# Attention with a woven feed-forward: gate tiles, an exponential, a bias, an up tile and a normalising step moved

## The chip, the cores and the metric

The kernel runs on one core of a Trainium2 chip. The metric is the device time of one execution in microseconds (us). The granted clock of TensorE is given as a share of its full speed; 1.00 is 2.4 GHz and 0.50 is 1.2 GHz.

## The reference

Four layers run one after the other over 8 sequences of 512 tokens with 128 channels: a state-space layer, a stack of six local-attention layers with feed-forward, a second state-space layer, and a mixture of experts, each with a residual and a layer norm. The change lies in the second one, whose core is:

```python
def ffn_layer(x, g, bln, W1, b1, W2, b2):
    mu = x.mean(-1, keepdims=True)
    var = ((x - mu) ** 2).mean(-1, keepdims=True)
    xn = (x - mu) / jnp.sqrt(var + 1e-05) * g + bln
    hg = xn @ W1 + b1
    a, gate = jnp.split(hg, 2, -1)
    return a * jax.nn.gelu(gate, approximate=False) @ W2 + b2

for i in range(DEPTH):          # 6
    x = attn_layer(shift_tokens(x), Wqkv[i], q_scale[i], k_scale[i], Wo[i]) + x
    x = ffn_layer(shift_tokens(x), ln_g[i], ln_b[i], W1[i], b1[i], W2[i], b2[i]) + x
```

The attention layer has 16 heads of 64: it projects to queries, keys and values, divides queries and keys by their norm, rotates them, takes the softmax of the scores in blocks of queries that each look at their own block and the one before, mixes the values and projects the result.

## The kernel before

Channels lie on the partitions, tokens on the free axis. The attention phase (`local_attention_phase`, from line 664) makes 48 passes, one for each of 6 layers and 8 sequences. A pass has 8 slots (h = 0 to 7). The work is a pipeline over slots and passes, written out by hand: each engine has its own program with its own `body`, and the programs meet only in semaphores (`wait_ge` and `then_inc`). An engine runs its list in order, so an instruction that waits holds back all that stand behind it.

In slot h of pass `it`, TensorE projects one tile of queries or keys into two banks (`project`), computes the scores of head pair h-3 in two halves (`scores`), transposes the probabilities of pair h-4 (`turn`), and mixes the values with them (`mix`); for the first slots these pairs belong to the pass before. The sum of squares over each head is a product with a matrix of ones (`norm`). Value tiles (`values`) share its bank, `bank_n`. The feed-forward of the pass before is woven in through `extra`, called three times a slot (e = 0, 1, 2): output projection, mean, variance, three gate tiles (`gate_up`, the second into `bank_n`), in the next pass's slot 0 three up tiles (`linear_up`) and in slot 1 three down tiles (`down`), all through the one bank `bank_f`. `norm` of slot 7 waits until the second GELU has read `bank_n` (line 980), the third gate tile until the first GELU has read `bank_f` (line 1066), and each later up tile until VectorE's `gated` has read the one before (line 1076).

ScalarE squares the projections, copies transposes, mixed heads and values out of PSUM, takes the exponential, computes the inverse norm in three steps (`inverse_norm`: Relu, Ln, Exp) and the GELUs. GELU needs another function table than the rest, so slot 7 has two table loads (lines 1238 and 1244). VectorE multiplies the projections by the rotation tables (`rotate`, four products), centres the scores on their maximum (`center`), lays the mask for the scores to come (`lay_mask`), sums the exponentials (`denominator`), and does residuals, centring, scaling and gating of the feed-forward. POOL adds squares (`add_squares`), joins the rotated halves (`join`), multiplies by the inverse norm (`normalise`) and divides the probabilities (`probabilities`). SP issues the DMAs: after every second slot it moves a quad of normalised queries and keys (`move_quad`, eight DMAs, line 856), and `normalise` waits until the quad before has been moved, as it writes the same tile.

Of the kernel before, what the change touches and what calls it, by code (L numbers as in the profile page):

```python
# [9 lines left out]
ALU = mybir.AluOpType  # L10
ACT = mybir.ActivationFunctionType
# [652 lines left out]
def local_attention_phase(nc, prefix, xT, x0T, const, w):  # L664
# [24 lines left out]
    with ExitStack() as ctx:  # L689
# [7 lines left out]
        chan = m.sb("chan", [P, 9])  # L697
# [24 lines left out]
        xn = m.sb("xn", [P, T])  # L722
# [232 lines left out]
        def _(pe):  # L955
# [133 lines left out]
            def extra(it, h, e, cur, prev, prev2):  # L1089

                if cur and e in V_AT.get(h, {}):
                    values(it, h, e, V_AT[h][e])
                if prev2:
                    if h == 0:
                        linear_up(it - 2, e)
                    if h == 1:
                        down(it - 2, e)
                if prev:
                    if h == 2 and e == 2:
                        attention_out(it, 0)  # L1100
                        attention_out(it, 1)
                    if h == 3:
                        attention_out(it, 2 + e)
                    if h == 4 and e == 0:
                        attention_out(it, 5)
                        attention_out(it, 6)
                    if h == 4 and e == 1:
                        attention_out(it, 7)
                    if h == 5 and e == 1:
                        mean(it - 1)  # L1110
                    if h == 6 and e == 0:
                        variance(it - 1)
                    if h == 7 and e == 0:
                        gate_up(it - 1, 0, it, cur)
                        gate_up(it - 1, 1, it, cur)

            def body(it, cur, prev, prev2):
                for h in range(SLOTS):
                    turned = prev if h < 4 else cur
                    scored = prev if h < 3 else cur  # L1120
                    if cur:
                        project(it, h)
                    if turned:
                        turn(it, h - 4, 0)
                    extra(it, h, 0, cur, prev, prev2)
                    if scored:
                        scores(it, h - 3, 0)
                    if turned:
                        mix(it, h - 4, 0)
                    extra(it, h, 1, cur, prev, prev2)  # L1130
                    if turned:
                        turn(it, h - 4, 1)
                    if h == 7 and prev:
                        gate_up(it - 1, 2, it, cur)
                    if cur:
                        norm(it, h, prev)
                    if scored:
                        scores(it, h - 3, 1)
                    if turned:
                        mix(it, h - 4, 1)  # L1140
                    extra(it, h, 2, cur, prev, prev2)
# [10 lines left out]
        def _(act):  # L1152
# [6 lines left out]
            def square_b(it, h):  # L1159
                act.wait_ge(t_ready.sem, t_ready.at(it, 4 * h + 2))  # L1160
                act.activation(sq[:, 1, :], bank_b[:, :], ACT.Square).then_inc(sq_ready.sem, 1)  # L1161
# [48 lines left out]
                act.wait_ge(lv_ready.sem, lv_ready.at(ft, 1))  # L1210
                act.activation(rstd[:, :], rstd[:, :], ACT.Exp, scale=-0.5).then_inc(rstd_ready.sem, 1)

            def add_bias(ft):
                act.wait_ge(xh_ready.sem, xh_ready.at(ft, 1))
                act.activation(xn[:, :], xn[:, :], ACT.Identity, bias=chan[:, 1:2]).then_inc(xn_ready.sem, 1)

            def gelu(ft, i):
                r = slice(0, HR[i])
                bank = bank_n if i == 1 else bank_f
# [3 lines left out]
            def body(it, cur, prev, prev2):  # L1223
                for h in range(SLOTS):
                    mixed = prev if h < 5 else cur
                    turned = prev if h < 4 else cur
                    scored = prev if h < 3 else cur
                    v = V_AT.get(h, {}) if cur else {}
                    if mixed:
                        copy_mixed(it, h - 5, prev)  # L1230
                    if cur:
                        square_a(it, h)
                    if turned:
                        copy_turned(it, h - 4, 0)
                    if cur:
                        square_b(it, h)
                    if h == 7 and prev:
                        act.preload_act_table_set(GELU_SET)
                        gelu(it - 1, 0)
                        gelu(it - 1, 1)  # L1240
                        if turned:
                            copy_turned(it, h - 4, 1)
                        gelu(it - 1, 2)
                        act.preload_act_table_set(EXP_LN_SET)
                    if 0 in v:
                        copy_values(it, v[0])
                    if scored:
                        exponential(it, h - 3, 0)
                    if 1 in v:
                        copy_values(it, v[1])  # L1250
                    if turned and not (h == 7 and prev):
                        copy_turned(it, h - 4, 1)
                    if h == 6 and prev:
                        inverse_deviation(it - 1)
                    if cur:
                        inverse_norm(it, h)
                    if h == 5 and prev:
                        center_square(it - 1)
                    if scored:
                        exponential(it, h - 3, 1)  # L1260
                    if 2 in v:
                        copy_values(it, v[2])
                    if h == 6 and prev:
                        add_bias(it - 1)

            act.preload_act_table_set(EXP_LN_SET)
            act.wait_ge(zeroed.sem, 5)
# [11 lines left out]
        def _(ve):  # L1279
# [55 lines left out]
            def scale_normed(ft):  # L1335
                ve.wait_ge(rstd_ready.sem, rstd_ready.at(ft, 1))
                ve.scalar_tensor_tensor(out=xn[:, :], in0=cen[:, :], scalar=chan[:, 0:1], in1=rstd[:, :],
                                        op0=ALU.mult, op1=ALU.mult).then_inc(xh_ready.sem, 1)

            def gated(ft, i):  # L1340
                r = slice(0, HR[i])
                ve.wait_ge(up_ready.sem, up_ready.at(ft, i + 1))
                ve.scalar_tensor_tensor(out=hid[r, i, :], in0=bank_f[r, :], scalar=chan[r, 3 + i:4 + i],
                                        in1=hid[r, i, :], op0=ALU.add, op1=ALU.mult).then_inc(hid_ready.sem, 1)
# [6 lines left out]
            def body(it, cur, prev, prev2):  # L1351
                for h in range(SLOTS):
                    scored = prev if h < 3 else cur
                    summed = prev if h < 4 else cur
                    if summed:
                        denominator(it, h - 4, 1)
                    if cur:
                        rotate(it, h)
                    if prev2 and h == 0:
                        gated(it - 2, 0)  # L1360
                    if prev2 and h == 2:
                        finish(it - 2, (it + SEQS - 2) % SEQS)
                    if scored:
                        center(it, h - 3, 0)
                        if cur or h < 2:
                            lay_mask(it, h - 2, 0)
                    if prev2 and h == 0:
                        gated(it - 2, 1)
                    if prev and h == 5:
                        subtract_mean(it - 1)  # L1370
                    if scored:
                        if h < 7:
                            denominator(it, h - 3, 0)
                        center(it, h - 3, 1)
                        if cur or h < 2:
                            lay_mask(it, h - 2, 1)
                        if h == 7:
                            denominator(it, h - 3, 0)
                    if prev2 and h == 0:
                        gated(it - 2, 2)  # L1380
                    if prev and h == 4:
                        residual(it - 1, (it + SEQS - 1) % SEQS)
                    if prev and h == 6:
                        scale_normed(it - 1)

            ve.memset(xs[HD:P, 0:1], 0.0)
            ve.memset(fs[HD:P, 0:1], 0.0).then_inc(zeroed.sem, 1)
# [26 lines left out]
        def _(pool):  # L1414
# [31 lines left out]
            def body(it, cur, prev, prev2):  # L1446
                for h in range(SLOTS):
                    scored = prev if h < 3 else cur
                    summed = prev if h < 4 else cur
                    if (cur and h >= 1) or (prev and h == 0):  # L1450
                        normalise(it, h - 1)
                    if summed:
                        probabilities(it, h - 4, 1)
                    if cur:
                        add_squares(it, h)
                        join(it, h)
                    if scored:
                        probabilities(it, h - 3, 0)
# [540 lines left out]
```

## Time and profile before

| | before |
|---|---|
| median of 3 runs | 5616.74 us (5608.3 to 5619.32) |
| profiled execution | 5614.01 us |
| its span, first to last instruction | 5612.1 us, mean granted clock 0.966 |
| TensorE busy | 5032.5 us, 90% |
| VectorE, ScalarE, POOL busy | 75%, 64%, 70% |

The page gives the busy time of each engine over the whole span. The attention phase fills about the middle two thirds of it. The timeline lists instructions in order of time: start, duration, engine, line, operation, output and inputs; consecutive ones of one line are merged with their count, and idle time ahead is in brackets with what ended it. A 512-column product of TensorE in f32 shows as two instructions. Ends of matmuls are modelled and pipelined, so the price of a unit of work on TensorE is best read from start to start.

### The profile page before, as it was taken

The numbers are of one execution on the slowest core, as the hardware profiler recorded it, in microseconds if no ns is written. First come the engines' busy times: TensorE is split into PE (matmuls) and PEld (weight loads), VectorE is DVE, ScalarE is ACT, GpSimd is POOL, SyncE is SP. The second block draws the span as 40 slices with busy tenths as digits, with TensorE's granted clock in tenths as the row PEclk, the third lists the DMA queues.
The fourth block names the chain that finished last, engine by engine and source line by source line (L and its number), as shares of the span: only waits on it lengthen the run. The fifth ranks groups of instructions, "written<-read, shape, count | busy, mean of one in ns | idle before, by whom it ended". The sixth has DMA issues, their size and how long they took to land. (4 is left out here: it accounts for less than half of the span.)

```text
span 5612.1 us, 115070 instructions
## 1 busy us (share of the span) xinstructions
PE 5032.5 (90%) x35572; PEld 2620.9 (47%) x35572; DVE 4228.8 (75%) x7371; ACT 3587.7 (64%) x6073; POOL 3942.2 (70%) x3460
## 2 busy tenths in 40 slices
PE   6777699999999999999999999999999966777798
PEld 2323255555555555555555555555555522332243
DVE  5777577877787778777878787878787835777666
ACT  5666467677766776777667766776677645666333
POOL 5777677777777777777777777777777715877400
PEclk8999899999999999999999999999999978999899
DMA  0000233334333443334333443334333300000000
GB/s 25 1 1 0 64 97 98 96 99 111 99 96 95 109 105 96 95 98 112 101 95 97 109 106 95 97 97 114 99 97 97 99 18 11 1 1 0 19 6 9
DMA packets 288616, 401.74 MB, mean 72 GB/s; under 512 B 99673, under 2 KB 107341, under 8 KB 288021
## 3 DMA queue, kind: packets, MB, share of 16 engines
q1 hardware_dynamic: 288468, 400.27, 28.3%
q14 instruction: 116, 0.94, 0.1%
q8 instruction: 32, 0.52, 0.0%
HBM read 24.72 MB, written 2.10 MB: 5 GB/s over the span
## 5 line engine op out<-in xcount | busy, mean ns | idle before, releaser
L1436 POOL TENSOR_TENSOR at_qn<-at_t,at_rn 128x512 f32<-128x512 f32 x768 | 961.4, 1273 | 575.9 <-ACT at_rn L1171 410.4
L1179 ACT ACTIVATE at_pr<-at_sc 128x384 f32<-128x384 f32 x768 | 396.3, 516 | 660.7 <-DVE at_sc L1306 660.2
L1302 DVE TENSOR_REDUCE at_mx<-at_bank_s 128x4 f32<-128x384 f32 x768 | 424.9, 553 | 510.8 <-PE at_bank_s L1006 509.4
L1006 PEld LDWEIGHTS at_bank_s<-at_qk 64*64 64x64 f32 x12288 | 530.7, 133 | 581.0 <-issue 581.0
L645 POOL TENSOR_TENSOR s_hc<-s_h,s_csb 128x512 f32<-128x512 f32 x512 | 637.0, 1268 | 234.1 <-DVE s_h L549 208.0
L1443 POOL TENSOR_TENSOR at_pr<-at_pr,at_rden 128x384 f32<-128x384 f32 x768 | 634.9, 827 | 219.4 <-DVE at_rden L1325 218.8
L1006 PE MATMUL at_bank_s<-at_qk 64*64 64x96 f32 x12288 | 676.0, 249 | 0.0
L262 PE MATMUL s_bank_y<-s_hc,ident 128*128 128x512 f32 x1024 | 543.6, 658 | 56.7 <-DVE s_y L507 56.7
L1417 POOL TENSOR_TENSOR at_sq<-at_sq 128x512 f32<-128x512 f32 x384 | 487.4, 1269 | 96.0 <-ACT at_sq L1161 96.0
L1016 PEld LDWEIGHTS at_bank_t<-ident,at_pr 128*96 128x96 f32 x3072 | 346.1, 126 | 405.1 <-issue 383.4
L1320 DVE TENSOR_REDUCE at_den<-at_pr 128x4 f32<-128x384 f32 x768 | 422.1, 550 | 142.9 <-ACT at_pr L1179 134.9
L1034 PE MATMUL at_bank_o<-at_pT,at_vals 96*64 96x64 f32 x12288 | 527.3, 228 | 1.8 <-ACT at_pT L1186 1.2
L1016 PE MATMUL at_bank_t<-ident,at_pr 128*96 128x128 f32 x3072 | 469.3, 275 | 45.1 <-POOL at_pr L1443 45.1
L1186 ACT ACTIVATE at_pT<-at_bank_t 96x512 f32<-96x512 f32 x768 | 449.8, 586 | 75.2 <-PE at_bank_t L1016 75.1
L420 ACT ACTIVATE s_bank_d<-s_delta,s_decay 128x512 f32<-128x512 f32 x512 | 346.2, 688 | 236.0 <-DVE s_h L549 221.6
L1424 POOL TENSOR_TENSOR at_t<-at_t 128x512 f32<-128x512 f32 x384 | 487.7, 1270 | 0.0
L1422 POOL TENSOR_TENSOR at_t<-at_t 128x512 f32<-128x512 f32 x384 | 487.2, 1269 | 0.0
L1034 PEld LDWEIGHTS at_bank_o<-at_pT,at_vals 96*64 96x64 f32 x12288 | 422.7, 137 | 95.9 <-issue 10.8
L549 DVE TENSOR_TENSOR_SCAN s_h<-s_bank_d,s_dBx 128x512 f32<-128x512 f32 x384 | 447.5, 1206 | 19.9 <-ACT s_bank_d L420 19.5
L1315 DVE COPY at_bank_s<-at_mask 128x384 f32<-128x384 f32 x768 | 430.7, 561 | 39.8 <-DMA at_mask<-in_at_mask 13.3
L1306 DVE TENSOR_TENSOR at_sc<-at_bank_s,at_mx 128x384 f32<-128x384 f32 x768 | 427.9, 557 | 30.6
L967 PE MATMUL at_bank_b<-at_xs,at_w_qk 128*128 128x512 f32 x768 | 406.0, 610 | 14.6 <-DMA at_w_qk<-in_at_w_qkv 8.2
(189 smaller groups left out, 9703.4 us busy)
## 6 DMA issues: line engine op xcount, KB each, us to landing
at_qk<-at_qn SPq DMA_DIRECT2D x1536, 128.0 KB, 2.4
at_vals<-at_vtok SPq DMA_DIRECT2D x384, 192.0 KB, 2.5
at_vals<-at_vtok SPq DMA_DIRECT2D x384, 128.0 KB, 2.5
at_vals<-at_vtok SPq DMA_DIRECT2D x288, 64.0 KB, 2.1
at_xs<-xT SPq DMA_DIRECT2D x48, 128.0 KB, 2.3
at_w_qk<-in_at_w_qkv SPq DMA_DIRECT2D x96, 64.0 KB, 2.1
at_fs<-xT SPq DMA_DIRECT2D x48, 128.0 KB, 2.2
at_xs<-xT SPq DMA_DIRECT2D x48, 127.8 KB, 2.4
```

What stands on the lines that cost most here:

```text
L262: pe.matmul(bank_y[c][:, :], const["ident"][:, :], hc[:, n % RING, c, :], start=(n == 0), stop=(n == NSTATE - 1)).then_inc(hc_used.sem, 1)
L549: ve.tensor_tensor_scan(h[:, n % RING, c, :], bank_d[c][:, :], src, 0.0, ALU.mult, ALU.add).then_inc(h_ready.sem, 1)
L645: pool.tensor_tensor(hc[:, n % RING, c, :], h[:, n % RING, c, :], csb[:, n % RING, :], ALU.mult).then_inc(hc_ready.sem, 1)
L1006: mm = pe.matmul(bank_s[f][rows, i * KB:(i + 1) * KB], qk[rows, r, u, 0, LOOK + c:LOOK + c + QB], qk[rows, r, u, 1, c:c + KB], start=False ...
L1016: mm = pe.transpose(bank_t[0:KB, i * P:(i + 1) * P], pr[:, f, i * KB:(i + 1) * KB], const["ident"][:, :])
L1034: mm = pe.matmul(bank_o[a * HD:(a + 1) * HD, k * QB:(k + 1) * QB], vals[:, k, c:c + HD], pT[:, f, i * P + a * QB:i * P + (a + 1) * QB], st ...
L1186: act.activation(pT[:, f, :], bank_t[0:KB, :], ACT.Copy).then_inc(pt_copied.sem, 1)
L1417: pool.tensor_tensor(sq[:, 0, :], sq[:, 0, :], sq[:, 1, :], ALU.add).then_inc(sqadd_ready.sem, 1)
L1422: pool.tensor_tensor(t[:, j, 0, :], t[:, j, 0, :], t[:, j, 1, :], ALU.subtract).then_inc(joined.sem, 1)
L1424: pool.tensor_tensor(t[:, j, 2, :], t[:, j, 2, :], t[:, j, 3, :], ALU.add).then_inc(joined.sem, 1)
L1436: pool.tensor_tensor(qn[:, j, half, :], t[:, j, 2 * half, :], rn[:, :], ALU.mult)\
L1443: pool.tensor_tensor(p3, p3, rden[:, f, :].unsqueeze(2).to_broadcast([P, HALF, KB]), ALU.mult)\
```

## The change

In slot 7 the first two gate tiles move from the first call of `extra` to the second, behind the first mix; the second half of the scores moves ahead of `norm`, and the third gate tile behind `norm`. In slot 0 the second up tile moves behind the second `turn`. On ScalarE the first exponential of slot 7 moves ahead of the first table load and the second directly behind the second load, ahead of `inverse_norm`. The layer-norm bias moves from ScalarE to VectorE. On VectorE the first denominator of slot 7 moves ahead of the second centring. On POOL the normalising of slot 7's tile, done in slot 0, moves behind the probabilities.

```diff
@@ TensorE, extra
-                    if h == 0:
+                    if h == 0 and e != 1:
                         linear_up(it - 2, e)
...
-                    if h == 7 and e == 0:
+                    if h == 7 and e == 1:
                         gate_up(it - 1, 0, it, cur)
                         gate_up(it - 1, 1, it, cur)
@@ TensorE, body
                     if turned:
                         turn(it, h - 4, 1)
+                    if h == 0 and prev2:
+                        linear_up(it - 2, 1)
+                    if scored and h == 7 and prev:
+                        scores(it, h - 3, 1)
+                    if cur:
+                        norm(it, h, prev)
                     if h == 7 and prev:
                         gate_up(it - 1, 2, it, cur)
-                    if cur:
-                        norm(it, h, prev)
-                    if scored:
+                    if scored and not (h == 7 and prev):
                         scores(it, h - 3, 1)
@@ ScalarE
-            def add_bias(ft):
-                act.wait_ge(xh_ready.sem, xh_ready.at(ft, 1))
-                act.activation(xn[:, :], xn[:, :], ACT.Identity, bias=chan[:, 1:2]).then_inc(xn_ready.sem, 1)
...
+                    if 0 in v:
+                        copy_values(it, v[0])
+                    if scored:
+                        exponential(it, h - 3, 0)
                     if h == 7 and prev:
                         act.preload_act_table_set(GELU_SET)
                         gelu(it - 1, 0)
                         gelu(it - 1, 1)
-                        if turned:
-                            copy_turned(it, h - 4, 1)
+                    if 1 in v:
+                        copy_values(it, v[1])
+                    if turned:
+                        copy_turned(it, h - 4, 1)
+                    if h == 7 and prev:
                         gelu(it - 1, 2)
                         act.preload_act_table_set(EXP_LN_SET)
-                    if 0 in v:
-                        copy_values(it, v[0])
-                    if scored:
-                        exponential(it, h - 3, 0)
-                    if 1 in v:
-                        copy_values(it, v[1])
-                    if turned and not (h == 7 and prev):
-                        copy_turned(it, h - 4, 1)
+                        if scored:
+                            exponential(it, h - 3, 1)
...
-                    if scored:
+                    if scored and not (h == 7 and prev):
                         exponential(it, h - 3, 1)
...
-                    if h == 6 and prev:
-                        add_bias(it - 1)
@@ VectorE
+            def add_bias(ft):
+                ve.wait_ge(xh_ready.sem, xh_ready.at(ft, 1))
+                ve.tensor_scalar(xn[:, :], xn[:, :], chan[:, 1:2], None, ALU.add).then_inc(xn_ready.sem, 1)
...
                     if scored:
-                        if h < 7:
-                            denominator(it, h - 3, 0)
+                        denominator(it, h - 3, 0)
                         center(it, h - 3, 1)
                         if cur or h < 2:
                             lay_mask(it, h - 2, 1)
-                        if h == 7:
-                            denominator(it, h - 3, 0)
...
                         scale_normed(it - 1)
+                        add_bias(it - 1)
@@ POOL
-                    if (cur and h >= 1) or (prev and h == 0):
+                    if cur and h >= 1:
                         normalise(it, h - 1)
                     if summed:
                         probabilities(it, h - 4, 1)
+                    if prev and h == 0:
+                        normalise(it, h - 1)
```

## Rows read from the trace of the kernel before

**Rows 1.** Windows view: busy us of PE, PEld, DVE, ACT, POOL; granted clock, DMA share.

```profile
1600.00:2200.00 600.00, 578.84 (x5054) 325.92 (x5055) 480.01 (x892) 422.21 (x730) 466.98 (x420) 1.00 0.41 101
```

**Rows 2.** Waits of TensorE from 1000 to 4500 us: total, times, longest.

```profile
PE at_bank_f L1069 <- ACT at_xn L1215: 39.8, 44, 0.9
PE at_bank_t L1016 <- POOL at_pr L1443: 32.5, 43, 0.8
PE at_bank_f L1078 <- DVE at_hid L1343: 27.0, 43, 0.6
PE at_bank_f L1069 <- ACT at_hid L1221: 8.9, 44, 0.2
```

**Rows 3.** Timeline of slot 7 of one pass, rows of three engines.

```profile
2491.34 0.60 PE L1016 MATMUL at_bank_t<-ident,at_pr 128*96 128x128 f32 x4
...
2492.00 0.71 ACT L1215 ACTIVATE at_xn<-at_xn,at_chan 128x512 f32<-128x512 f32 x1
2492.12 0.55 DVE L1320 TENSOR_REDUCE at_den<-at_pr 128x4 f32<-128x384 f32 x1 [0.70 <-ACT at_pr L1179]
...
2492.90 0.75 DVE L1288 SCALAR_TENSOR_TENSOR at_t<-at_bank_b,at_scales,at_sines 128x512 f32<-128x512 f32 x1
...
2493.56 0.59 ACT L1186 ACTIVATE at_pT<-at_bank_t 96x512 f32<-96x512 f32 x1
...
2494.95 1.28 ACT L1238 ACT_TABLE_LOAD   x1
...
2496.24 0.56 DVE L1306 TENSOR_TENSOR at_sc<-at_bank_s,at_mx 128x384 f32<-128x384 f32 x1
...
2496.84 0.68 ACT L1221 ACTIVATE at_hid<-at_bank_n,at_chan 114x512 f32<-114x512 f32 x1
```

**Rows 4.** Timeline of slot 0 of the next pass (2500.53 to 2512.38).

```profile
2500.53 1.12 PE L967 MATMUL at_bank_b<-at_xs,at_w_qk 128*128 128x512 f32 x2
...
2503.07 0.57 ACT L1192 ACTIVATE at_oT<-at_bank_o 128x512 f32<-128x512 f32 x1
2503.09 2.50 POOL L1436 TENSOR_TENSOR at_qn<-at_t,at_rn 128x512 f32<-128x512 f32 x2
...
2505.80 5.20 SPq L856 DMA_DIRECT2D at_qk<-at_qn  x8
...
2512.97 2.50 POOL L1436 TENSOR_TENSOR at_qn<-at_t,at_rn 128x512 f32<-128x512 f32 x2 [1.39 <-DMA at_qk<-at_qn]
```

**Rows 5.** Timeline of slot 1 on TensorE, which begins at 2512.38.

```profile
2512.38 1.02 PE L967 MATMUL at_bank_b<-at_xs,at_w_qk 128*128 128x512 f32 x2
...
2518.73 0.60 PE L1016 MATMUL at_bank_t<-ident,at_pr 128*96 128x128 f32 x4
...
2519.17 1.02 PE L981 MATMUL at_bank_n<-at_sq,at_heads 128*128 128x512 f32 x2
...
2520.12 0.88 PE L1006 MATMUL at_bank_s<-at_qk 64*64 64x96 f32 x16
...
2520.93 0.69 PE L1034 MATMUL at_bank_o<-at_pT,at_vals 96*64 96x64 f32 x16
```

**Rows 6.** Groups of VectorE by line: busy us, mean ns of one, idle before.

```profile
L1741 DVE COPY ex_xm<-xT 128x512 f32 x7 | 2.9, 416 | 0.0
```

**Rows 7.** State-space phase: three TensorE waits (timeline); busy and granted clock (windows).

```profile
83.36 0.39 PE L301 MATMUL s_bank_c<-s_bc,s_pick 96*128 96x512 bf16 x1 [2.32 <-ACT s_csb L426]
...
478.89 0.61 PE L301 MATMUL s_bank_c<-s_bc,s_pick 96*128 96x512 bf16 x1 [3.86 <-ACT s_csb L426]
...
536.76 0.39 PE L301 MATMUL s_bank_c<-s_bc,s_pick 96*128 96x512 bf16 x1 [2.32 <-ACT s_csb L426]
...
480.00:482.00 2.00, 2.00 (x4) 0.50 0.00 0
...
232.00:234.00 2.00, 1.54 (x3) 0.50 0.00 0
234.00:236.00 2.00, 2.00 (x4) 0.67 0.02 4
```

## The prediction

> **What bounds the kernel now.** I read the page first: TensorE is busy for 90% of the span, more than any other engine. The windows view then says where. In a stretch of the attention phase TensorE is busy for 96% of the time at the full granted clock, and the next engine for 80% [rows 1]. So in this phase the time is TensorE's own work plus what TensorE waits for, and the view of waits lists all of that: four waits in 44 passes, 39.8, 32.5, 27.0 and 8.9 us, nothing else [rows 2]. Their sum is 108.2 us, or 2.46 us a pass. All four stand in slot 7 and in slot 0 of the pass behind it; the reader should see in the timeline that slots 1 to 6 have none, and that slot 1 gives the bare prices on TensorE, start to start: scores 0.81 us, a 512-column product 0.95 (0.86 ahead of another one), four transposes 0.44; the mix, 0.69 with its modelled end, counts 0.61 [rows 5].
>
> Counted from the end of the transposes of slot 7 (2491.34 + 0.44 = 2491.78) the four waits are: first gate tile 1.07 us (it starts at 2492.85); third gate tile and head norm behind the first and second GELU, 0.51; the transposes of slot 0, 0.92; second up tile, 0.70. That is 3.2 us with the queue's own small delays, against 2.46 by the view [rows 3, 4]. Whatever the change gains must come out of these, at most 3.2 x 47 = 150 us; 47 is the number of passes that have both a projection and a feed-forward part.
>
> **The change, part by part**, as a walk through the same pass (span times of before, so that each can be compared).
>
> *Slot 7 up to the GELUs.* The bias leaves ScalarE: its 0.71 us go [rows 3], 0.61 from start to start, and the copy of the mixed heads, the square and the first copy of transposes behind it move up by as much, the last from 2493.56 to 2492.95. On VectorE the bias falls into the gap that ends at 2492.12 with 0.70 us idle [rows 3]. VectorE shows no such operation on 128x512; the nearest rows are a copy in SBUF, 0.42 us [rows 6], and a product of two tensors, 0.75 [rows 3]. The scaling that it follows ends at 2491.42; at 0.42 it is hidden by that gap, at 0.75 the denominator starts 0.08 later, 4 us in 47 passes. I take the copy's price, as it too has one input. The Trainium skill, "VectorE: DVE Perf Modes", the part on mode 2x_2P, says that an fp32 operation with a single SBUF source can run at two elements a cycle and a two-source one cannot; the two rows agree with it, and by its rule the cost is the lower end, nothing.
>
> TensorE no longer meets the first gate tile behind the transposes. Scores start at 2491.87 and are done at 2492.68; the mix then waits for ScalarE's copy of the transposes, 2492.95 + 0.59 = 2493.54, so it starts at about 2493.65: a new wait of 0.97 in place of the 1.07. Behind it: first gate tile 2494.26, second 2495.13, transposes 2496.09, second scores 2496.55 to 2497.40. POOL's probabilities and the mask are there before.
>
> *The exponential in front of the GELUs.* This is the step that decides. ScalarE runs in order. Before, the table load stood behind the second square of slot 7 and began as that ended, at 2494.95 [rows 3]. Now the exponential stands there, and it waits for VectorE's centred scores. VectorE gets to them only after the four products of the rotation, and these start at 2492.90 behind the denominator, which waited until 2492.12 for ScalarE's exponential [rows 3]; nothing ahead of that is changed. Before, the centring ended at 2496.24 + 0.56 = 2496.80. With the scores done early it can start right behind the rotation, 0.12 sooner, so 2496.68. ScalarE is then idle for 1.8 us. Exponential 2496.71 to 2497.23; table load 1.28, to 2498.52; GELUs at 2498.53 and 2499.12, the second done at 2499.80. Before, it was done at 2497.52 [rows 3]: 2.28 us later.
>
> *The norm of slot 7* waits for the second GELU, as before, and now also stands ahead of the third gate tile. TensorE is free at 2497.4 and starts it at 2499.95: a new wait of 2.5 us. Third gate tile 2500.81, mix 2501.77, and the next pass's projection, 0.83 behind the mix as before (a loop turn lies there), at 2502.60 instead of 2500.53. The slot is 2.07 us longer.
>
> *Slot 0.* The third GELU runs from 2501.87 to 2502.56, the table load to 2503.85, then the second exponential, which stood last before, and only then the three steps of the inverse norm: 2504.29, 2505.0, 2505.75 to 2506.47. Before, they were over when the copy of the mixed heads began at 2503.07 [rows 4]; this is now at 2506.37. So ScalarE enters the slot 3.3 us later and TensorE 2.07 later. On TensorE: the transposes no longer wait (denominator and probabilities are early), 0.92 gained; the value product waits for the first inverse-norm step, 0.2; the mix for a late copy, 0.3; the second up tile, now behind the second transposes, for VectorE's first gating, which comes behind the rotation, which waits for ScalarE's square (2507.43): gating done 2509.51, up tile 2509.56, a wait of 0.5 where 0.70 stood. Then norm 2510.42, scores 2511.37, mix 2512.18, third up tile 2512.80, and slot 1 begins at 2513.76 instead of 2512.38: **+1.38 us**.
>
> *Normalising moved, and the DMA queue.* POOL's normalising of the last slot needs the inverse norm (2506.47), so it runs from 2506.55 to 2509.05; before, from 2503.09 to 2505.59 [rows 4]. That it now stands behind the probabilities keeps these from waiting. But SP's eight transfers of the query and key tiles follow it, and POOL's next normalising waits for them: issued at 2505.80, released at 2512.97, 7.17 us later [rows 4]. Now they go out at 2509.26 and release POOL at 2516.4. Behind that wait are queued the normalising (2.5), the probabilities (0.83) and the sum of squares (1.27), which is done at 2520.95; the norm of slot 1 wants it 6.79 us into the slot [rows 5], at 2520.55. A new wait of about 0.55 us. From slot 2 on all engines stand to TensorE as before.
>
> **Sum.** Gone: 1.07 + 0.51 + 0.92 + 0.70 = 3.2. New: 0.97 + 2.5 + 0.2 + 0.3 + 0.5 + 0.55 = 5.0. By the walk +1.38 + 0.55 = 1.93 us a pass, x 47 = 91 us. The profiled execution took 5614.0 us (2.7 below the median of the runs), so **5705 us**.
>
> **TensorE's clock** is a cost that the attention phase does not show. In the first phase a wait of 3.86 us is followed by 0.50 of the clock, the lower of its two levels, for some 6 us; of the seven waits of 2.32 to 2.50 us there (the first at 83.36, the last at 536.76) two are followed by a fall, which takes 0.50 x 2 + 0.33 x 2 = 1.7 us of work, and five are not [rows 7]. The new wait before the norm is 2.5 us. Bounds: none, or 1.7 us in every pass, 80 us; two in seven would be 23. I take none, since TensorE is busier around this wait than around those. The Trainium skill, "TensorE: Matmul & The Clock Gate", Part 1, says that the throttled state is the default and that activity lifts it; by that rule an idle stretch in every pass speaks against the change, and the seven rows agree with it in part.
>
> **The rivals.**
> 1. *The clock falls in most passes.* Price up to 80 us on top: 5730 to 5790. For it: two of seven rows. Against it: the busier surroundings. Chance 13%.
> 2. *The delay is partly taken up.* If the DMAs release POOL in time and the inverse norm's delay is hidden by the gating, what is left is less than 1.38 us a pass: 5630 to 5670, with 5650 (0.8 us x 47) as its middle. Against it: each link from the second GELU to the second up tile is a wait for a finished instruction. Chance 12%.
> 3. *The waits go and the GELUs don't slip.* Place: the exponential on ScalarE. It decides whether the centred scores are there when the square ends (2494.95) or 1.8 us later. If VectorE had them by then, the GELUs would be only an exponential (0.42) later, the norm wait about 0.5, and some 2.0 to 2.6 us a pass would be won: 5490 to 5520, and 5600 if only half comes. For it: TensorE hands over the scores 2.8 us sooner. Against it: the rotation is ahead of them on VectorE and no edit moves it. Chance 15%.
> 4. *Both sides cancel* within what a measurement of this kernel can tell from no change (0.2%): 5605 to 5628. Chance 7%.
>
> **How the numbers follow.** Forecast 53%, its own range 5670 to 5730. Rivals 1, 2 and 4 add 13, 12 and 7, rival 3 has 15. Slower 0.78, same 0.07, faster 0.15. The range reaches down to 5612 (all of rival 2 and some of 4) and up to 5785 (forecast plus the clock in all passes).
>
> **What would show it.** Of the changed kernel: ScalarE idle for about 1.8 us before the exponential in slot 7, waiting for VectorE; the table load near 2497.2 in this pass's terms, 2.3 us later than before; the largest wait of TensorE at the head norm for a GELU, about 2.5 us x 47; a smaller one of the mix for ScalarE's copy; none of the slot-0 transposes. POOL's first normalising released by DMA with a longer idle time. The granted clock around the norm tells rival 1. Wrong I am if the table load starts within half a microsecond of the square's end, or if the norm's wait is below 1 us.

## The result and the profile after

| | before | changed |
|---|---|---|
| median of the runs | 5616.67 us | 5735.08 us (5731.56 to 5742.80, 4 runs) |
| ratio | 1 | 1.0215, 95% interval 1.0198 to 1.0233 |
| profiled execution, span | 5614.0, 5612.1 us | 5742.8, 5741.0 us |
| mean granted clock of TensorE | 0.966 | 0.960 |

The change makes the kernel 2.1% slower, 118 us by the medians. The profiled execution of the changed kernel, from which the traces below come, was the longest of its four, 129 us above the profiled one of before.

First the windows view of the same stretch as in [rows 1] (busy us of PE, PEld, DVE, ACT and POOL, granted clock, DMA share):

```profile
1600.00:2200.00 600.00, 570.46 (x4953) 321.12 (x4952) 468.97 (x873) 401.31 (x697) 454.34 (x410) 0.99 0.39 98
```

Every engine does less in the same time, and the granted clock is no longer 1.00. TensorE has 8 us more idle time here although part of its work ran slower. The view of TensorE's waits from 1000 to 4500 us (total, times, longest) has new names in it, to be held against [rows 2]:

```profile
PE at_bank_n L981 <- ACT at_hid L1221: 100.9, 42, 2.4
PE at_bank_o L1034 <- ACT at_pT L1190: 37.2, 42, 0.9
PE at_bank_n L981 <- POOL at_sq L1418: 13.7, 43, 0.6
PE at_bank_f L1078 <- DVE at_hid L1346: 11.0, 35, 0.3
PE at_bank_o L1034 <- issue: 6.9, 33, 0.2
```

Three of the four old waits are gone: first gate tile for the bias, transposes for the probabilities, third gate tile for the first GELU. The second up tile's has shrunk from 0.6 to 0.3. In their place stands one of 2.4 us in each pass, the head norm's for the second GELU, then the mix's 0.9 for ScalarE's copy, and the slot-1 norm's for POOL. The five add up to 169.7 us in 42 passes, 4.0 a pass, against 2.46 before. That is 1.6 more, while a pass becomes 2.1 us longer (below): the small delays between TensorE's units are not in this list.

The timeline of slot 7 shows how the long one comes about (start, duration, engine, line; idle time ahead in brackets). To compare with [rows 3], add 690.27 to the times of this pass:

```profile
1800.40 0.74 DVE L1336 SCALAR_TENSOR_TENSOR at_xn<-at_cen,at_chan,at_rstd 128x512 f32<-128x512 f32 x1
1801.18 0.49 DVE L1341 TENSOR_SCALAR at_xn<-at_xn,at_chan 128x512 f32<-128x512 f32 x1
1801.31 0.51 ACT L1183 ACTIVATE at_pr<-at_sc 128x384 f32<-128x384 f32 x1
...
1803.36 0.69 PE L1034 MATMUL at_bank_o<-at_pT,at_vals 96*64 96x64 f32 x16 [0.88 <-ACT at_pT L1190]
1804.07 0.60 ACT L1165 ACTIVATE at_sq<-at_bank_b 128x512 f32<-128x512 f32 x1 [0.81 <-DVE at_t L1289]
1805.85 0.56 DVE L1305 TENSOR_TENSOR at_sc<-at_bank_s,at_mx 128x384 f32<-128x384 f32 x1
1806.44 0.53 ACT L1183 ACTIVATE at_pr<-at_sc 128x384 f32<-128x384 f32 x1 [1.77 <-DVE at_sc L1305]
1806.99 1.28 ACT L1242 ACT_TABLE_LOAD   x1
...
1808.87 0.68 ACT L1221 ACTIVATE at_hid<-at_bank_n,at_chan 114x512 f32<-114x512 f32 x1
...
1809.60 1.13 PE L981 MATMUL at_bank_n<-at_sq,at_heads 128*128 128x512 f32 x2 [2.41 <-ACT at_hid L1221]
...
1812.33 1.28 ACT L1251 ACT_TABLE_LOAD   x1
1812.34 1.12 PE L967 MATMUL at_bank_b<-at_xs,at_w_qk 128*128 128x512 f32 x2
```

ScalarE's square ends at 1804.67 and ScalarE then does nothing for 1.77 us, because the next instruction in its list is the exponential, and VectorE's centring ends at 1806.41. The table load stands behind it, the GELUs behind that, and the norm on TensorE behind the second GELU. Slots 0 and 1 of the next pass, to be held against [rows 4]:

```profile
1816.44 2.51 POOL L1437 TENSOR_TENSOR at_qn<-at_t,at_rn 128x512 f32<-128x512 f32 x2 [0.51 <-ACT at_rn L1175]
...
1819.15 5.21 SPq L856 DMA_DIRECT2D at_qk<-at_qn  x8
...
1823.66 1.02 PE L967 MATMUL at_bank_b<-at_xs,at_w_qk 128*128 128x512 f32 x2
...
1826.37 2.50 POOL L1437 TENSOR_TENSOR at_qn<-at_t,at_rn 128x512 f32<-128x512 f32 x2 [2.95 <-DMA at_qk<-at_qn]
...
1830.93 1.13 PE L981 MATMUL at_bank_n<-at_sq,at_heads 128*128 128x512 f32 x2 [0.32 <-POOL at_sq L1418]
```

POOL's normalising is late, its transfers leave late, and the next normalising is released 7.22 us after the transfers were issued.

A pass takes 80.05 us before, from the first table load of one pass to that of the next. Of the kernel before, this is the load behind the one at 2494.95 in [rows 3]:

```profile
2575.00 1.28 ACT L1238 ACT_TABLE_LOAD   x1
```

In the changed kernel a pass takes 82.1 to 82.2 us, but for three of 26, where its two table loads lie 5.34 us apart, as here. In 21 of 47 passes they lie 5.76 to 6.88 apart. The next pass is one of these, with the third gate tile and the projection on TensorE, and the windows view (busy us, granted clock) around them:

```profile
1889.17 1.28 ACT L1242 ACT_TABLE_LOAD   x1
...
1892.75 1.61 PE L1069 MATMUL at_bank_f<-at_xn,at_w 128*113 128x512 f32 x2
...
1895.10 1.28 ACT L1251 ACT_TABLE_LOAD   x1
1895.34 1.66 PE L967 MATMUL at_bank_b<-at_xs,at_w_qk 128*128 128x512 f32 x2
```

```profile
1811.00:1815.00 4.00, 3.84 (x27) 1.00 0.00 0
1889.00:1893.00 4.00, 1.60 (x13) 1.00 0.00 0
1893.00:1895.00 2.00, 2.00 (x16) 0.51 0.00 0
1895.00:1897.00 2.00, 2.00 (x11) 0.64 0.00 0
```

Behind the same wait at the norm, the clock stays at its upper level in the one pass and falls to 0.50 for some 3 us in the other; the gate tile and the projection take 1.61 and 1.66 us instead of 1.02 and 1.12. The excess over 5.34 us adds up to 20.4 us over the 47 passes.

So the 118 us are 47 x 2.09 = 98 us that come with the waits and 20 us of lower clock. In the profiled executions the stretch from the first load of the first pass to that of the 47th is 119 us longer; the other 10 of the 129 us lie ahead of and behind it.

### The profile page after: what moved, and what is told of

The parts are those of the page before. It is cut to its first block and busy times, and to the rows that moved or that the text cites. A ratio compares the mean times of both kernels' runs of the same rounds, so it can differ in the third digit from the quotient of the medians.

```text
span 5741.0 us, 115070 instructions
## 1 busy us (share of the span) xinstructions
PE 5089.3 (89%) x35572; PEld 2644.8 (46%) x35572; DVE 4249.8 (74%) x7419; ACT 3554.4 (62%) x6025; POOL 3940.9 (69%) x3460
## 5 line engine op out<-in xcount | busy, mean ns | idle before, releaser
L981 PE MATMUL at_bank_n<-at_sq,at_heads 128*128 128x512 f32 x768 | 414.6, 622 | 144.1 <-ACT at_hid L1221 112.9
L549 DVE TENSOR_TENSOR_SCAN s_h<-s_bank_d,s_dBx 128x512 f32<-128x512 f32 x384 | 447.8, 1208 | 19.9 <-ACT s_bank_d L420 19.5
```

The source lines that it names most:

```text
L549: ve.tensor_tensor_scan(h[:, n % RING, c, :], bank_d[c][:, :], src, 0.0, ALU.mult, ALU.add).then_inc(h_ready.sem, 1)
```

## The experiments

### The wait filled with work

```diff
                 if h == SLOTS - 1 and prev:
+                    pe.wait_ge(t_ready.sem, t_ready.at(it, 4 * SLOTS))
+                    pe.wait_ge(sq_ready.sem, sq_ready.at(it, 2 * SLOTS))
+                    for _ in range(2):
+                        pe.matmul(bank_b[:, :], heads[:, :], cosines[:, 0, :], start=True, stop=True)
                     pe.wait_ge(gate_ready.sem, gate_ready.at(it - 1, 2))
```

> The changed kernel, with two extra products of TensorE (heads by cosines, into a bank that is free there) issued ahead of the norm of slot 7, where TensorE waits 2.4 us for the second GELU. They add 1.72 us of work inside that wait and nothing else; the output is not touched. Theory (part of the loss is TensorE's clock, which falls behind the new wait in some passes): the passes whose two table loads lie 5.8 to 6.9 us apart go back to 5.34, every pass takes 82.1 us, and the time falls by about 20 us, from 5735 to 5710 to 5718. Rival (the longer passes come from something else, transfers or weights): time as the changed kernel within 5 us, 5730 to 5743, and the same mix of distances. If the extra products stood in the way of the norm, it would be slower than 5743.

Measured: 5715.6 us (5710.3 to 5716.6), ratio to before 1.0176, interval 1.0159 to 1.0193; 19.5 us less than the changed kernel, with 94 products more. The timeline shows them inside the wait (two f32 products are four instructions), and the norm waits only for what is left:

```profile
1802.79 1.99 PE L983 MATMUL at_bank_b<-at_cosines,at_heads 128*128 128x512 f32 x4
...
1805.26 1.12 PE L985 MATMUL at_bank_n<-at_sq,at_heads 128*128 128x512 f32 x2 [0.49 <-ACT at_hid L1225]
```

The distance of the two table loads is 5.33 or 5.34 us in all 47 passes, and a pass takes 82.15. So the longer passes were the clock's, and the clock fell because TensorE was idle there; the clock's share of the loss is 20 us.

### The exponential put back

```diff
-                    if scored:
+                    if scored and not (h == 7 and prev):
                         exponential(it, h - 3, 0)
...
                         act.preload_act_table_set(EXP_LN_SET)
                         if scored:
+                            exponential(it, h - 3, 0)
                             exponential(it, h - 3, 1)
...
-                        denominator(it, h - 3, 0)
+                        if h < 7:
+                            denominator(it, h - 3, 0)
                         center(it, h - 3, 1)
                         if cur or h < 2:
                             lay_mask(it, h - 2, 1)
+                        if h == 7:
+                            denominator(it, h - 3, 0)
```

> The changed kernel with one step undone: the first exponential of slot 7 goes back behind the GELUs and the second table load, and its denominator on VectorE back behind the second centring (it would hold the second centring otherwise). All else stays changed. Theory (the exponential in front of the GELUs holds them by the time that VectorE needs for the rotation): the first table load follows the square at once again, the norm waits 0.2 us or less instead of 2.4, the transposes of slot 0 wait again, for 1.5 to 1.8 us; by the walk 80.1 us a pass, 5605 to 5635. Rival (the later gate tiles or the moved norm cost it, the exponential only a part): 5670 or above.

Measured: 5648.0 us (5643.5 to 5653.6), ratio 1.0060, interval 1.0043 to 1.0076. That is 87 of the 118 us back, but 13 above the range that was expected, and below the rival's. The waits of TensorE, and the third GELU:

```profile
PE at_bank_t L1016 <- POOL at_pr L1448: 71.5, 43, 1.7
PE at_bank_o L1034 <- ACT at_pT L1190: 38.3, 43, 0.9
PE at_bank_n L981 <- POOL at_sq L1422: 13.9, 43, 0.6
...
1784.06 0.69 ACT L1221 ACTIVATE at_hid<-at_bank_f,at_chan 113x512 f32<-113x512 f32 x1 [1.60 <-PE at_bank_f L1069]
```

The norm's wait for the GELU is gone from the list and the transposes' is back, longer than before (1.66 against 0.76): the third GELU waits 1.60 us for its gate tile, which now stands behind the norm, and both exponentials stand behind it. A pass takes 80.62 us, not the 80.1 of the walk: slot 1 begins 21.05 us behind the transposes of slot 7, as before (21.04), and the slot-1 norm's wait for POOL comes on top. So the other parts of the change cost 0.57 us a pass by themselves, 27 us.

### The exponential alone

```diff
+                    if scored and h == 7 and prev:
+                        exponential(it, h - 3, 0)
                     if h == 7 and prev:
                         act.preload_act_table_set(GELU_SET)
...
-                    if scored:
+                    if scored and not (h == 7 and prev):
                         exponential(it, h - 3, 0)
...
-                        if h < 7:
-                            denominator(it, h - 3, 0)
+                        denominator(it, h - 3, 0)
                         center(it, h - 3, 1)
...
-                        if h == 7:
-                            denominator(it, h - 3, 0)
```

(against the kernel before)

> The kernel before with one part of the change alone: the first exponential of slot 7 ahead of the first table load, and its denominator ahead of the second centring, as the change has them. Theory (the exponential holds the GELUs until VectorE has centred the scores, whatever stands around it): the first table load 2.4 us later, the third gate tile waits 2.8 us for the first GELU instead of 0.2, the transposes of slot 0 no longer wait, the second up tile waits longer; by the walk +2.0 us a pass, 94 us, and up to 40 more where TensorE's clock falls behind the wait: 5700 to 5755. Rival (it costs only together with the later gate tiles): 5660 or below.

Measured: 5714.6 us (5703.3 to 5720.1), ratio 1.0167, interval 1.0147 to 1.0187. Its waits:

```profile
PE at_bank_f L1069 <- ACT at_hid L1221: 110.0, 42, 2.6
PE at_bank_f L1069 <- ACT at_xn L1215: 38.1, 42, 0.9
PE at_bank_f L1078 <- DVE at_hid L1345: 30.7, 29, 1.2
```

The long wait is there without the later gate tiles, only at another instruction: the third gate tile's, 2.6 us for the first GELU. Passes at full clock take 82.06 us, +2.01; some are longer by 0.1 to 1.4 us, as in the changed kernel. The exponential's place is enough for most of the loss. With it the other parts add 0.08 us a pass (2.09 against 2.01), where they cost 0.57 without it; that their cost then lies beside the long wait fits this, but no run shows it part by part.

### The centring made early

```diff
+                    if scored and h == 7 and prev:
+                        center(it, h - 3, 0)
                     if cur:
                         rotate(it, h)
...
+                        if not (h == 7 and prev):
+                            center(it, h - 3, 0)
...
+                    if scored and h == 7 and prev:
+                        exponential(it, h - 3, 0)
+                    if h == 7 and prev:
+                        act.preload_act_table_set(GELU_SET)
                     if cur:
                         square_b(it, h)
```

(and the exponential and the first table load taken out of their places behind the second square)

> The changed kernel with the exponential still in front, but what it waits for made early: in slot 7 VectorE centres the first half of the scores ahead of the rotation, and ScalarE takes the exponential and the table load ahead of the second square. Theory (the exponential waits only because the centring stands behind the rotation on VectorE): the table load comes at about 2494.6 in the terms of the pass shown, 2.6 us earlier than in the changed kernel, the wait at the norm falls from 2.4 to about 0.5 us, the clock stays up; about 80.0 us a pass, 5600 to 5635. Rival (the rotation being 1.2 us later costs as much, through squares, POOL and the norm): 5690 or above.

Measured: 5623.1 us (5619.2 to 5629.6), ratio 1.0018, interval 1.0008 to 1.0027; 80.17 us a pass, and no pass with a longer distance of its table loads. ScalarE and the norm in slot 7:

```profile
2410.81 0.52 ACT L1183 ACTIVATE at_pr<-at_sc 128x384 f32<-128x384 f32 x1 [0.45 <-DVE at_sc L1308]
...
2411.36 1.28 ACT L1238 ACT_TABLE_LOAD   x1
...
2414.72 1.12 PE L981 MATMUL at_bank_n<-at_sq,at_heads 128*128 128x512 f32 x2 [0.42 <-POOL at_sq L1424]
```

The exponential waits 0.45 us instead of 1.77, and the norm 0.42, now for POOL, instead of 2.4. With the exponential in front of the GELUs, but fed in time, the whole change costs 0.12 us a pass and 0.2% instead of 2.1%: the place was wrong with VectorE's order as it was.

### Three steps undone, one at a time

The bias back on ScalarE:

```diff
                     if 2 in v:
                         copy_values(it, v[2])
+                    if h == 6 and prev:
+                        add_bias(it - 1)
```

> The changed kernel with one step undone: the layer-norm bias back on ScalarE. Theory (the bias lies beside the long wait and matters to nothing that ends last): the mix of slot 7 waits 0.6 us longer, the norm 0.6 less, a pass still takes 82.1 us; the time within 6 us of the changed kernel, apart from the clock, which may fall in fewer passes as the idle time is split differently (5712 to 5741). Rival (the bias on VectorE brings or costs its 0.6 us in every pass, 28 us): 5763 or above, or 5707 or below.

Measured: 5724.9 us (5721.2 to 5730.4), 10 below the changed kernel. At full clock a pass takes 82.15 us as in the changed kernel. The waits have only been split otherwise:

```profile
PE at_bank_n L981 <- ACT at_hid L1225: 64.5, 36, 1.8
PE at_bank_o L1034 <- ACT at_pT L1190: 62.8, 42, 1.5
```

1.5 before the mix and 1.8 before the norm, in place of 0.9 and 2.4. Six passes of 47 have their table loads 6.4 us or more apart, the others 5.34 or 5.40; the excess is 7.7 us in all, 13 less than in the changed kernel, so what is gained is the clock's. In VectorE's list of the changed kernel (above) the bias costs 0.49 us and ends at 1801.67, ahead of the exponential that VectorE waits for (to 1801.82): hidden, as the walk had it.

The second up tile back ahead of the transposes:

```diff
-                    if h == 0 and e != 1:
+                    if h == 0:
                         linear_up(it - 2, e)
```

> The changed kernel with one step undone: the second up tile of slot 0 back ahead of the second transposes. The tile cannot start before VectorE's first gating is done, so the transposes (0.44 us) that stand ahead of it in the changed kernel fall behind it. Theory (each step on the chain into slot 1 counts, less what another wait takes up): slot 0 is 0.45 us longer, but the norm of slot 1, which waits 0.3 us for POOL, waits less; 0.1 to 0.45 us a pass, 5738 to 5756. Rival (the up tile's place is worth nothing): within 3 us of the changed kernel's 5735.

Measured: 5732.1 us (5730.4 to 5741.8). The rival is right: the step is worth nothing. At full clock a pass takes 82.15. The up tile waits 0.9 us instead of 0.3, and the slot-1 norm's wait for POOL, 13.7 us in total, has shrunk to 1.0: what TensorE loses in slot 0 it does not wait in slot 1.

The normalising back ahead of the probabilities:

```diff
-                    if cur and h >= 1:
+                    if (cur and h >= 1) or (prev and h == 0):
                         normalise(it, h - 1)
                     if summed:
                         probabilities(it, h - 4, 1)
-                    if prev and h == 0:
-                        normalise(it, h - 1)
```

> The changed kernel with one step undone: POOL's normalising of the last slot's tile back ahead of the probabilities. Theory (the inverse norm is late, and what is queued behind it on POOL is then late too): the probabilities of slot 0 come after 2.5 us of normalising, the second transposes 1.2 us later than in the changed kernel, the norm of slot 0 0.8 later, of which the wait in slot 1 takes up 0.3; 0.5 us a pass, 5750 to 5770. Rival (POOL has room, the place does not matter): 5742 or below.

Measured: 5780.5 us (5777.4 to 5783.5), 45 above the changed kernel and 10 above the range. The second transposes of slot 0 now wait 1.4 us for POOL's probabilities:

```profile
PE at_bank_t L1016 <- POOL at_pr L1444: 57.1, 41, 1.4
```

The few passes at full clock take 82.45 us, +0.3, which is 14 us. The rest is the clock: 44 of 47 passes have their table loads 6.0 us or more apart, and the excess over 5.34 is 52 us, 31 more than in the changed kernel. So this step of the change is one that helps once the inverse norm is late. Why the clock falls in almost every pass here, behind the same wait of 2.4 us at the norm, is open: no run settles it.

### The gate tiles in TensorE's idle places

In the kernel with the early centring the mix of slot 7 still waits for ScalarE's copy in every pass, which is its largest wait:

```profile
PE at_bank_o L1034 <- ACT at_pT L1190: 39.0, 44, 0.9
```

To that kernel:

```diff
                     if scored:
                         scores(it, h - 3, 0)
+                    if h == 7 and prev:
+                        gate_up(it - 1, 0, it, cur)
                     if turned:
                         mix(it, h - 4, 0)
...
-                    if cur:
-                        norm(it, h, prev)
                     if h == 7 and prev:
                         gate_up(it - 1, 2, it, cur)
+                    if cur:
+                        norm(it, h, prev)
```

(and the first gate tile taken out of `extra`)

> The kernel with the early centring (exponential in front, fed early), and two moves on TensorE in slot 7: the first gate tile goes between the first scores and the first mix, where TensorE waits 0.9 us for ScalarE's copy, and the third gate tile stands ahead of the norm again, as in the kernel before. Theory (with the GELUs early, TensorE's own idle places can take the gate tiles): slot 7 shrinks by 0.9 us, the third GELU, the table load and the inverse norm come 0.9 earlier, slot 0 waits less for them; 78.2 to 78.6 us a pass against 80.05 of before, 5525 to 5560, faster than both kernels. Rival (the chain from the third GELU to the inverse norm sets slot 0 and gives nothing back): 5575 or above.

Measured: 5542.8 us (5542.3 to 5545.3), ratio to before 0.9872, interval 0.9857 to 0.9887; 78.45 us a pass. That is 80 us below the kernel with the early centring, so the places that the change gave to the first and the third gate tile cost that much against these; how the 80 us divide between the two is not shown, as they were moved together.

The last run changes POOL's order in slot 1:

```diff
-                    if cur and h >= 1:
+                    if cur and h >= 2:
                         normalise(it, h - 1)
...
                     if cur:
                         add_squares(it, h)
+                    if cur and h == 1:
+                        normalise(it, h - 1)
```

> The same as the kernel with the woven gate tiles, and in slot 1 POOL normalises the first tile behind the sum of squares instead of ahead of it, so that the norm of slot 1 does not wait for the transfers that release the normalising. Theory (the wait of the norm in slot 1 is that of the DMAs through POOL's queue): that wait, 0.3 to 0.5 us a pass, goes, 5510 to 5545 and 12 to 25 us below the woven kernel. Rival (the wait moves to slot 2, where the next things behind the normalising are wanted): within 6 us of the woven kernel.

Measured: 5518.3 us (5512.2 to 5529.4), ratio 0.9827, interval 0.9813 to 0.9841; 78.0 us a pass. The waits of the two kernels between 1000 and 4300 us, first the woven one, then this one:

```profile
PE at_bank_f L1069 <- ACT at_hid L1222: 14.5, 42, 0.3
PE at_bank_n L981 <- POOL at_sq L1425: 12.8, 41, 0.6
PE at_bank_f L1078 <- DVE at_hid L1350: 1.1, 4, 0.3
```

```profile
PE at_bank_f L1069 <- ACT at_hid L1222: 14.6, 42, 0.3
PE at_bank_f L1078 <- DVE at_hid L1350: 1.3, 4, 0.5
```

Of some 103 us of waits in 42 passes before (2.46 each) 16 are left. The mix's wait is gone from both lists, and the norm's for POOL from the second. This is the fastest kernel here, 98 us faster than before. It keeps all parts of the change but the places of the first and third gate tile and, on ScalarE, of the exponential and the table load; it adds the early centring and POOL's order in slot 1.

## Why the prediction was right, and where it missed

It forecast 5705 us, with a range of its own of 5670 to 5730, and 5735 was measured: 5 us above that range, at the low end of rival 1 (5730 to 5790). The direction and the walk through the waits hold; the step that failed is the term for TensorE's clock, put at nothing where it cost 20 us.

*The exponential in front of the GELUs* was the deciding step, and holds: ScalarE idle 1.77 us (1.8 in the walk), the table load at 2497.26 in the walk's terms (2497.24), the second GELU done at 2499.82 (2499.80). The exponential alone, at +2.01 us a pass, and the early centring, which takes the loss away, show that it is the cause of the waits.

*The norm* starts at 2499.87 (2499.95), the next projection at 2502.61 (2502.60); the mix waits 0.88 us (0.97).

*Slot 0, and the DMA queue.* The second up tile starts at 2509.62 (2509.56), slot 1 at 2513.93 (2513.76), the transfers release POOL after 7.22 us (7.17), and slot 2 begins at 2524.65, 2.14 us later than before (1.93). Of the 0.2 us that are missing in the walk, 0.06 stand at the second up tile, 0.11 between it and slot 1, where the walk let TensorE's units follow each other at bare price, and 0.04 in slot 1. The prediction's list of waits leaves out such small steps: 5.0 new less 3.2 gone are 1.8 us, where its walk has 1.93. Over all passes this part cost 98 us, and the walk had 91.

*TensorE's clock* is the term that missed. I took none of the 0 to 80 us, since TensorE is busier around this wait than around those of [rows 7]. That reason failed: in 21 of 47 passes the clock fell, and it cost 20 us. Two of seven passes at 1.7 us each, 23 us, would have come close, but partly by luck: the clock fell more often (21 of 47) and each fall cost less (0.97 us). The Trainium skill, "TensorE: Matmul & The Clock Gate", Part 1, has the throttled state as the default, which activity lifts; the filled wait agrees, as work that is not needed takes 19.5 us off.

*The rivals.* Rival 1 came true in part, in 21 of 47 passes instead of most. Rivals 2 and 4 did not: the delay was not taken up, and nothing cancelled. Rival 3 asks for VectorE to have the centred scores in time, which the early centring brings about; but that kernel took 5623 us, not 5490 to 5520, as the mix and the norm still waited. With the gate tiles moved as well it was 5543, and 5518 with POOL's order in slot 1.

*The bias*: taken at the copy's 0.42 us, it takes 0.49 and is hidden. The Trainium skill, "VectorE: DVE Perf Modes", on mode 2x_2P, has two elements a cycle for one fp32 source in SBUF; 0.49 for this operation against 0.74 for the scaling ahead of it on the same tile agrees.

*The parts that should help*: the first transposes of slot 0 do not wait any more, and the normalising's new place is worth 45 us against its old one in the changed kernel. The up tile's new place, which I counted as 0.70 to 0.5, is worth nothing, since the next wait takes up what it gives.

## What to carry to other kernels

Before an instruction is moved ahead in an in-order queue, look at when its input is ready, on the engine that makes it, and at everything that then stands behind it; here 1.8 us of waiting moved a table load, three GELUs and a norm. Where the order is to be kept, move the producer too: here the exponential in front of the GELUs, with the centring ahead of the rotation on VectorE, cost 0.2% instead of 2.1%, and other work then went into the idle place that TensorE still had. A wait on TensorE is to be priced twice, as time and as a chance of a lower clock behind it.

## What the runs showed of the hardware

An idle stretch of 2.4 us in TensorE, once in 82 us of otherwise dense work, was followed by half the clock for some 3 us in 21 of 47 passes, which stand in groups of up to five consecutive ones; in the kernel with the normalising put back, whose passes are 0.3 us longer, in 44 of 47. What decides which passes are hit is open. With 1.7 us of needless products in the same place it was followed by none. With two waits of 1.5 and 1.8 us instead of 0.9 and 2.4 it was six of 47.
